# DTW alignment in a Flamingo block: third pair of distance blocks read in two parts, row number added by GpSimd instead of a matmul

**Trace summary.** How to read it: one execution, slowest core, us unless ns; L and a number is a source line. 1 busy time by engine, 2 the same in 40 slices (tenths; PEclk the granted TensorE clock), 3 DMA queues, 4 the chain that set the end, 5 groups by cost and what they waited for, 6 DMA issues and landing times.

```text
span 490.7 us, 7368 instructions
## 1 busy us (share of the span) xinstructions
PE 400.1 (82%) x2601; PEld 261.2 (53%) x2601; DVE 316.6 (65%) x844; ACT 211.9 (43%) x382; POOL 91.3 (19%) x161
## 2 busy tenths in 40 slices
PE   1999674688888696659999899955798678999996
PEld 0344232455555264315995677743676545666665
DVE  4554375689889699993944327658988165855444
ACT  2587363567767421201913434330578524222221
POOL 4700022233333222220000000002666100000000
PEclk9999795555555555555899899985799989999999
DMA  7999898943330033320049000000000000000001
GB/s 249 377 369 301 188 213 166 213 158 130 131 129 4 16 132 128 132 98 0 1 136 343 3 1 0 1 0 2 0 3 2 3 3 0 0 2 1 1 0 37
DMA packets 28204, 45.08 MB, mean 92 GB/s; under 512 B 3203, under 2 KB 25460, under 8 KB 27780
## 3 DMA queue, kind: packets, MB, share of 16 engines
q1 hardware_dynamic: 28164, 44.57, 28.9%
HBM read 38.69 MB, written 5.88 MB: 91 GB/s over the span
## 4 chain that ended last, share of the span: by engine, by line
PE 53%; DVE 16%; ACT 11%; DMA 11%; issue 7%; SPq 1%; POOL 0%; ACTq 0%; DVEq 0%
PE PS L702 10%; DMA dist<-CA 6%; PE PS L712 5%; DVE mrow L1215 5%; PE PS L674 5%; PE PS L891 4%; PE PS L893 4%; DMA R<-dist 4%; PE PS L567 3%; PE PS L845 3%; DVE mrow L1219 3%; PE PS L580 3%; PE PS L582 3%; ACT CA L1077 3%; PE PS L583 2%
## 5 line engine op out<-in xcount | busy, mean ns | idle before, releaser
L567 PEld LDWEIGHTS PS<-R,cst 128*128 128x128 f32 x138 | 37.6, 309 | 42.6 <-issue 39.8
L484 POOL TENSOR_TENSOR diff<-R 128x188 f32<-128x188 f32 x70 | 34.8, 497 | 106.7 <-DVE PS L1179 106.7
L1186 DVE TENSOR_TENSOR_SCAN R<-PS,R 128x188 f32<-128x188 f32 x70 | 42.3, 605 | 17.8 <-ACT R L941 13.6
L498 POOL TENSOR_TENSOR CA<-CA,mrun 112x2000 f32<-112x2000 f32 x8 | 28.2, 3530 | 133.6 <-DVE mrun L1374 133.6
L1289 DVE SCALAR_TENSOR_TENSOR X<-PS,sm,X 128x128 f32<-128x128 f32 x112 | 31.9, 345 | 32.1 <-PE PS L702 30.8
L567 PE MATMUL PS<-R,cst 128*128 128x1 f32 x138 | 33.3, 310 | 21.9 <-ACT R L941 20.2
L1112 ACT ACTIVATE CA<-PS 128x448 f32<-128x448 f32 x32 | 17.4, 543 | 51.7 <-PE PS L893 48.5
L1426 DVE TENSOR_TENSOR CA<-CA,PS 128x448 f32<-128x448 f32 x32 | 19.7, 621 | 25.2 <-ACT CA L1112 11.4
L1165 DVE TENSOR_SCALAR CA<-PS,st 128x376 f32<-128x376 f32 x32 | 19.4, 609 | 25.7 <-PE PS L558 22.5
L551 PE MATMUL PS<-CA,cst 128*64 128x376 f32 x128 | 29.1, 537 | 6.8 <-ACT CA L928 6.1
L702 PEld LDWEIGHTS PS<-CA 128*128 128x128 f32 x224 | 28.3, 198 | 7.9 <-issue 4.5
(11 more groups left out here) (200 smaller groups left out, 808.5 us busy)
## 6 DMA issues: line engine op xcount, KB each, us to landing
VM<-in_ctxT SPq DMA_DIRECT2D x9, 752.0 KB, 10.7
CA<-in_ctx SPq DMA_DIRECT2D x1, 6000.0 KB
R<-in_ctx SPq DMA_DIRECT2D x1, 6000.0 KB
dist<-CA SPq DMA_DIRECT2D x32, 165.4 KB
R<-dist SPq DMA_DIRECT2D x6, 661.5 KB, 9.8
VM<-in_ctxT SPq DMA_DIRECT2D x4, 744.0 KB, 11.2
CA<-in_ctxT SPq DMA_DIRECT2D x3, 752.0 KB, 11.6
CA<-in_w SPq DMA_DIRECT2D x2, 1024.0 KB, 8.3
```

The costliest lines, as they stand in the source:

```text
L484: pool.tensor_tensor(slot(diff[:, (t - 1) // 2 % 3], t - 1), Rv[:, t - 1, 1:SW], Rv[:, t - 1, 0:BR], ALU.subtract).then_inc(v_g, 1)
L498: pool.tensor_tensor(sS[0:112, u % 3], sS[0:112, u % 3], top[:, :, None].to_broadcast([112, 16, KC]), ALU.subtract).then_inc(a_sub, 1)
L567: pe.matmul(PS[:, 7, t:t + 1], C("shift"), Rv[:, t, BR:BR + 1], start=True, stop=True).then_inc(w_shift, 1)
L1186: dve.tensor_tensor_scan(Rv[:, t, 1:SW], slot(best, t), Rv[:, t, 1:SW], Rv[:, t, 0:1], ALU.min, ALU.add).then_inc(w_row, 1)
```

**Old kernel.**

| what | value |
|---|---|
| median of three runs | 492.55 us |
| profiled execution, its own time | 493.33 us |
| its span | 490.7 us |
| mean granted TensorE clock | 0.798; 0.5 in the page's slices from 74 to 233 us |
| GpSimd TENSOR_TENSOR L484, 128x188 f32, x70 | 497 ns each |
| GpSimd TENSOR_TENSOR L498, 112x2000 f32, x8 | 3530 ns each |
| DVE scan L1186, 128x188, x70 | 605 ns each |
| GB/s in the slice from 61 to 74 us, and the next | 213, 166 |
| read of a block pair, KB of one of its two transfers | 661.5 |
| write of one tile, KB of one of its two transfers | 165.4 |

**Computes.**

```python
D = _pairwise_euclidean(small, large)
first = d_row[0] + prev_row[0]
r = d_ij + jnp.minimum(jnp.minimum(up, left), diag)          # R, cell by cell
...
choice = jnp.argmin(jnp.stack([cd, cu, cl]))                 # backtrack: diagonal, up, left
ni = jnp.where(choice <= 1, i - 1, i)
nj = jnp.where((choice == 0) | (choice == 2), j - 1, j)
...
expanded = jnp.zeros((T_large, d), dtype=small.dtype).at[j_idx].add(contrib)
```

**Patch.** The third pair of blocks (kk = 2) is read as the fourth was: rows 0 to 13 at once, the others after the first part of the fourth pair. The matmul that put the row numbers into the sum is gone. ScalarE now writes the sum into `vb`, a ring of two bf16 tiles, and GpSimd adds the row numbers and writes `Vw`; those who waited for ScalarE's choice before the path search (DVE, and the load of `nat[1]`) wait for GpSimd's.

```diff
-            for k in range(2):
-                if t == LAG * (NBLK - 2 + k) + QF:
-                    eng.wait_ge(in_dl[k], 16)
+            for k in range(4, NBLK):
+                if t == LAG * k + QF:
+                    eng.wait_ge(in_dl[k - 4], 16)
...
-            def read(kk):
+            def read(kk, q0=0, q1=NQ):
                 sp.wait_ge(pool_init, 2 * RP + 1)
                 for n in range(4 * kk, 4 * kk + 4):
                     sp.wait_ge(d_wr[n % DRING], 32 * (n // DRING + 1))
-                for q0, q1 in ((0, NQ),) if kk < 3 else ((0, QF), (QF, NQ)):
-                    for k in (2 * kk, 2 * kk + 1):
...
+                for k in (2 * kk, 2 * kk + 1):
...
-                    read(n // 4 - 1)
-            read(3)
+                    read(n // 4 - 1, 0, NQ if n < 13 else QF)
+            read(3, 0, QF)
+            read(2, QF, NQ)
+            read(3, QF, NQ)
...
+            def placed(m):
+
+                pool.wait_ge(v_u, m + 1)
+                pool.tensor_tensor(Vw[:, 2 * m:2 * m + 2, 1:SW], vb[:, m % 2, :].rearrange("p (n r) -> p n r", n=2),
+                                   rowb[:, None, 1:SW].to_broadcast([128, 2, BR]), ALU.add).then_inc(v_r, 1)
+
             for t in range(1, SLOTS):
...
+                if t % 2 and t >= 7:
+                    placed((t - 7) // 2)
+            for m in range((SLOTS - 7) // 2, NV // 2):
+                placed(m)
...
-                pe.matmul(PS[:, 6, 0:2 * BR], oneb[:], rowb[0:1, None, 1:SW].to_broadcast([1, 2, BR]), start=True, stop=False)
                 pe.wait_ge(v_c, m + 1)
-                pe.matmul(PS[:, 6, 0:2 * BR], weigh[:, 1, :], cb[:, m % 2, :], start=False, stop=False)
+                pe.matmul(PS[:, 6, 0:2 * BR], weigh[:, 1, :], cb[:, m % 2, :], start=True, stop=False)
                 pe.matmul(PS[:, 6, 0:2 * BR], weigh[:, 2, :], zb[:, m % 3, :], start=False, stop=True).then_inc(v_w2, 1)
...
             def made(m):
                 act.wait_ge(v_w2, m + 1)
-                act.activation(Vw[:, 2 * m:2 * m + 2, 1:SW], PS[:, 6, 0:2 * BR].rearrange("p (n r) -> p n r", n=2),
-                               ACT.Identity, bias=C("vbias")).then_inc(v_u, 1)
+                if m >= 2:
+                    act.wait_ge(v_r, m - 1)
+                act.activation(vb[:, m % 2, :], PS[:, 6, 0:2 * BR], ACT.Identity, bias=C("vbias")).then_inc(v_u, 1)
...
-            dve.wait_ge(v_u, NV // 2)
+            dve.wait_ge(v_r, NV // 2)
```

More of the change, by code:

```diff
@@ L156, in flamingo @@
         mrow = sb("mrow", [128, SW], BF16)
+        vb = sb("vb", [128, 2, 2 * BR], BF16)
         rowb = sb("rowb", [128, SW + 1], BF16)
@@ L267, in flamingo @@
         in_d = [sem(f"in_dist{k}") for k in range(NBLK)]
-        in_dl = [sem(f"in_dist_late{k}") for k in range(2)]
+        in_dl = [sem(f"in_dist_late{k}") for k in range(4)]
         w_min = sem("wave_min")
@@ L281, in flamingo @@
         v_u = sem("choice_made")
+        v_r = sem("choice_rows_added")
         in_gather = sem("in_gather")
@@ L417, in read @@
                     sp.wait_ge(d_wr[n % DRING], 32 * (n // DRING + 1))
-                for q0, q1 in ((0, NQ),) if kk < 3 else ((0, QF), (QF, NQ)):
-                    for k in (2 * kk, 2 * kk + 1):
-                        w = min(SW, NK - BR * k + 1)
-                        sp.dma_start(Rv[k::NBLK, 1 + LAG * k + q0:1 + LAG * k + q1, 0:w],
-                                     DR[kk, :, q0:q1, SW * (k % 2):SW * (k % 2) + w]).then_inc(in_dl[k % 2] if q0 else in_d[k], 16)
+                for k in (2 * kk, 2 * kk + 1):
+                    w = min(SW, NK - BR * k + 1)
+                    sp.dma_start(Rv[k::NBLK, 1 + LAG * k + q0:1 + LAG * k + q1, 0:w],
+                                 DR[kk, :, q0:q1, SW * (k % 2):SW * (k % 2) + w]).then_inc(in_dl[k - 4] if q0 else in_d[k], 16)
             for n in range(CTS):
@@ L443, in _ @@
             sp.dma_start(nat[0][0:KC], ctx.rearrange("b (p c) d -> p b c d", c=NC)[:, 0:8]).then_inc(in_nat, 16)
-            sp.wait_ge(v_u, NV // 2)
+            sp.wait_ge(v_r, NV // 2)
             sp.dma_start(nat[1][0:KC], ctx.rearrange("b (p c) d -> p b c d", c=NC)[:, 8:16]).then_inc(in_nat2, 16)
```

**Effect.** Run time stayed within half a per cent, down by 0.42%.

The changed kernel took 488.53 us, the median of 20 runs (485.96 to 491.12), and the kernel before 490.81 us in 20 runs (488.62 to 514.78, where the second longest took 493.17). The ratio is 0.9958, with 0.9938 to 0.9979 as its 95% interval: faster, by 0.4% and not by 2.7%. The profiled execution took a span of 487.9 us, at a mean granted clock of 0.800. In the views of after, L580 is the shift, L594 and L595 are the two weighed matmuls that are left, L953 the edge, L966, L972 and L978 ScalarE's parts of the choices, L1187, L1192 and L1199 DVE's excess, minimum and scan, L493 GpSimd's difference and L486 its new add.

A forecast was written before the change was run, and what follows sets the result against it. A TensorE-ScalarE loop was taken to bound two table steps at 2.63 us, then, without the matmul, DVE's scans at 2.34. Sum: 492.5 - 8.2 - 4.6 - 0.3 = 479.4 us; predicted 479.5, range 476 to 485.

The forecast's parts named there:

- The step that failed: Path-cost table rows: GpSimd's add, estimated 0.8 us, with two subtractions 1.8 of 2.34 us, should not be on the loop.
- The sum of that term: Path-cost table, 89 to 164 us: without the row-number matmul, 0.29 us saved on each of some 28 pairs, about 8.2 us.
- The other way out: Path-cost table: GpSimd's adds hold DVE up their whole 0.8 us; pair 3.15 us, kernel about 503; slower by over 2%: 0.05.
- The reads: Stall for third and fourth pairs of blocks: 0.99 MB no longer ahead, at 213 GB/s about 4.6 us saved.
- The tail: Before the path search: one last add costs 0.9 us, last rounds without a matmul give about 1.2 back; 0.3 saved.

**Why the prediction was wrong.**

The prediction was 479.5 us, 476 to 485, faster by 2.7%. Measured were 488.53 us against 490.81, faster by 0.4%.

- **Main cause of the outcome.** The part of the change that moves the row numbers from a matmul to GpSimd cost 3.3 us by itself (493.84 us against 490.54, with the reads left as they were), and the new reads gave 5.1 (485.41 us, with the row-number matmul put back and GpSimd's add taken out). The move to GpSimd costs because its 0.82 us add, once every two steps, holds up DVE's minimum, whose two inputs both lie in SBUF: 0.77 us instead of 0.36. With the adds in place and one input of the minimum read from PSUM the minimum took 0.36 us again and the kernel 477.38 us; with neither the add nor the matmul it took 477.21.
- **The step that failed** is that GpSimd's add, which with the two subtractions makes 1.8 us of work in a round (two steps) of 2.34, runs "in stretches where it idles, so it should not be on the loop". GpSimd did have the time, and the estimate of 0.8 us for the add was right (0.823 measured). What counts is which DVE instruction runs beside it. In the kernel before, GpSimd's subtraction was released by the minimum, and so it ran beside the excess and the scan, each with one input in PSUM. The new add is the first work of GpSimd in these steps that reaches into a minimum.
- **The Trainium skill** bears on this in "SBUF — State Buffer". Section "Who interferes with whom": a DVE instruction with two SBUF inputs contends with a GpSimd instruction that reads SBUF, while one with at most one SBUF input, outside the 2-port modes, does not. Section "Summary: rules for kernel authors": the second to issue waits until the first has finished. By that rule the minimum waits out the add. The traces agree, but for 0.13 us: it ended 0.23 us behind the add, a little less than its own 0.36, and was free with one input in PSUM. The page also says that a GpSimd instruction that only writes SBUF does not hold such a DVE instruction up; no run here shows that.
- **The sum of that term.** Taking the matmul out was forecast to give 0.29 us in each of some 28 rounds, 8.2 us, from 2.63 us down to DVE's own 2.34. That part was right: without an add the round was 2.34 us. The hold of 0.41 us comes on top and makes 2.74. So the 57 steps behind the reads went from 74.74 to 78.13 us, a loss of 3.4 us where 8.2 were to be gained. With the hold out of the way the rest of the sum comes out: the forecast savings of 8.2, 4.6 and 0.3 us make 13.1, and the kernel with the minimum's input in PSUM took 13.2 us less than the kernel before (477.38 against 490.54, with about 3 us either way as the interval).
- **The other way out** that the prediction named was this mechanism, with a hold of the add's whole 0.8 us, at about 503 us (28 rounds at 3.15 us, with the other terms kept, give 502.2). It was mis-sized as well: the add starts 0.28 us before the minimum, while the scan still runs, and the minimum ends 0.23 us after it. The hold is therefore half of the add, 0.41 us. With the round at 2.74 us and the other terms kept, the forecast would have been 492.5 + 3.1 (28 rounds at 2.74 us and not 2.63) - 4.6 - 0.3 = 490.7 us. That sum starts from the median of three runs; from the 490.81 us of 20 runs it gives 489.0, where 488.53 was measured.
- **The reads** were forecast at 4.6 us, by 0.99 MB less ahead of the last write. In the traces the last write took 3.54 us and not 9.49, and the scan behind it came 5.8 us earlier; in the times the reads alone gave 5.1. The size was a little low because the 0.99 MB were divided by 213 GB/s, the rate of the slice from 61 to 74 us, while the write was under way from 75.7 to 85.2 us and the next slice moved 166: 0.99 MB in the 5.95 us that the write became shorter are 167 GB/s. The mechanism was right, and the late parts landed in time: the 57 steps behind the reads took 28.5 rounds of 2.74 us (78.1 us), which leaves no room for another wait, and from 84 us on the trace has no wait for a read of distances.
- **The tail** was forecast at 0.3 us less, and from the last scan to the path search it was 0.22 us less (5.04 to 4.82), with the last add in it (0.82 us from 165.15, the path search at 166.01).

**What to carry to other kernels.**

Before work goes to GpSimd because it has idle time, list the DVE instructions that will run beside it, and look for those with both inputs in SBUF: each can wait until GpSimd's instruction is over, and the price goes by what is left of that instruction when DVE gets there, not by its whole length (here 0.54 us were left of 0.82, and 0.41 were lost). An input in PSUM took each DVE instruction seen here out of this. A group of rows whose mean grows though nobody touched it is the sign: take its smallest, median and largest duration, and see what the other engine does at the long ones.

**What the runs showed of the hardware.**

- The hold does not show as idle time: the profile gives it as busy time of the DVE instruction (0.77 us for 0.36 us of work), and DVE's busy time in the stretch from 100 to 158 us rose from 52.23 to 56.56 us. By the row of idle time DVE looked unhindered.
- One add of GpSimd ran through the end of a scan, a whole minimum and most of an excess without lengthening any of them (0.60, 0.36 and 0.35 us), where each of them had an input in PSUM.
- A write of 165.4 KB, the last of four, took 9.49 us to land with 1.32 MB of reads issued just ahead of the four and 3.54 us with 0.33 MB.
- From 100 to 158 us TensorE did 44.31 us of matmuls after the change and 50.20 before, and the granted clock was 0.50 (1.2 GHz) in both. Taking the matmul out did not change the level.
